# A two-block graph network: a maximum moved ahead on VectorE, an addition cut in three and moved ahead on GpSimd

### What does this kernel compute?

```python
# block 1, twice per graph
u = where(upper, h @ m_left.T, h @ m_right.T) / sqrt(384)
e = exp(u) * adj
ctx = (e / (e.sum(-1) + 1e-10)) @ (h @ W_lin.T + b_lin)
h = relu((ctx - mean) / (std + 1e-3) * a + b)
x1 = layernorm(x + h)
# block 2: 12 heads of 32 features, masked by adj
scores = q @ k.T / sqrt(32) + beta * adj      # -9e15 where adj == 0
out = layernorm(x1 + concat(softmax(scores) @ v))
```

### What does the change do?

On VectorE, `heads(8)` stands ahead of `mask_exponentials(1)` and `project(1, 4)` instead of behind them. On GpSimd, `add_x1` works on one third of the columns at a time, each as soon as VectorE has read that third of the values, and the three parts stand ahead of `roots(0)`. `z_ready` counts three per graph, and `out_stats` waits for all three. The last graph's addition after the loop is cut in the same way.

```diff
--- before.py
+++ after.py
@@ -60,7 +60,7 @@
     "e_hi1": SC, "e_lo1": SC, "c_ready": SC * LAYERS, "var_ready": LAYERS + 1,
     "t_ready": SC, "h_hi": DC, "h_lo": DC, "rows_shifted": 1, "y_ready": 1, "row_stats": SC * LAYERS, "stats_ready": 1, "x1_ready": 1,
     "masked_ready": 1, "amask_ready": 1, "x1t_lo": 2, "qk_lo": DC, "v_ready": SC, "max_done": HEADS,
-    "pt_dve": len(PT_ON_VECTOR), "recip_ready": DC, "pv_read": DC, "z_ready": 1, "x1_kept": 1, "stats2_ready": 1, "var2_ready": 1, "out_ready": 1,
+    "pt_dve": len(PT_ON_VECTOR), "recip_ready": DC, "pv_read": DC, "z_ready": DC, "x1_kept": 1, "stats2_ready": 1, "var2_ready": 1, "out_ready": 1,
 
     "masks_ready": 1, "e_masked0": SC, "e_lo0": SC, "root_ready": LAYERS + 1, "root2_ready": 1, "xt_lo": 1,
     "var_shifted": 1, "var2_shifted": 1,
@@ -833,7 +833,7 @@
 
             def out_stats(g):
 
-                dve.wait_ge(sig["z_ready"], count("z_ready", g, 1))
+                dve.wait_ge(sig["z_ready"], count("z_ready", g, DC))
                 for i in range(SC):
                     last = nc.vector.bn_stats(stats2[:, i, :], o[:, i, :])
                 last.then_inc(sig["stats2_ready"], 1)
@@ -1125,9 +1125,9 @@
                     heads(7)
                     mask_exponentials(0)
                     mask_scores(1, 1)
+                    heads(8)
                     mask_exponentials(1)
                     project(1, 4)
-                    heads(8)
                     first_weight(8)
                     heads(9)
                     heads(10)
@@ -1221,11 +1221,13 @@
                 nc.gpsimd.tensor_copy(umask[:, 0, P:2 * P], adj_rows[:, 0, P:S])
                 nc.gpsimd.tensor_copy(umask[:, 1, P:2 * P], adjt_rows[:, 1, 0:P]).then_inc(sig["masks_ready"], 1)
 
-            def add_x1(g):
-
+            def add_x1(g, chunk):
+
+                cols = slice(chunk * P, chunk * P + P)
                 pool.wait_ge(sig["x1_kept"], count("x1_kept", g, 1))
-                pool.wait_ge(sig["pv_read"], count("pv_read", g, DC))
-                nc.gpsimd.tensor_tensor(o[:], o[:], new_values[:], ALU.add).then_inc(sig["z_ready"], 1)
+                pool.wait_ge(sig["pv_read"], count("pv_read", g, chunk + 1))
+                nc.gpsimd.tensor_tensor(o[:, :, cols], o[:, :, cols], new_values[:, :, cols], ALU.add)\
+                    .then_inc(sig["z_ready"], 1)
 
             def keep_x1(g):
 
@@ -1266,9 +1268,11 @@
                 if gat:
                     inverse_root(mv, root, t, "var_ready", LAYERS + 1, "var_shifted", "root_ready")
                 mask_exponentials()
+                if older:
+                    for chunk in range(DC):
+                        add_x1(t - 1, chunk)
                 roots(0)
                 if older:
-                    add_x1(t - 1)
                     last_root(t - 1)
                     normalise_out(t - 1)
                 if gnn and more:
@@ -1282,7 +1286,8 @@
             split_x(0)
             masks(0)
             bodies(pool, body)
-            add_x1(B - 1)
+            for chunk in range(DC):
+                add_x1(B - 1, chunk)
             last_root(B - 1)
             normalise_out(B - 1)
```

### Where does the old version spend its time?

How to read it: one execution, slowest core, us unless ns; L and a number is a source line. 1 busy time by engine, 2 the same in 40 slices (tenths; PEclk the granted TensorE clock), 3 DMA queues, 4 the chain that set the end, 5 groups by cost and what they waited for, 6 DMA issues and landing times.

```text
span 1820.0 us, 45420 instructions
## 1 busy us (share of the span) xinstructions
PE 1728.5 (95%) x13338; PEld 1639.8 (90%) x13338; DVE 1413.7 (78%) x4333; ACT 993.4 (55%) x2828; POOL 553.0 (30%) x710
## 2 busy tenths in 40 slices
PE   7999999999999999999999999999999999999975
PEld 7999999999999999999999999999999999999963
DVE  4878777878777878777878777878777878778863
ACT  3356555556555556555556555556555556555554
POOL 2223233233233233233233233233233233233212
PEclk8999999999999999999999999999999999999987
DMA  5123332223332223332223322223332223332212
GB/s 177 44 66 85 81 84 61 70 68 83 81 84 61 69 69 84 81 81 62 69 70 85 81 78 63 70 69 85 81 78 63 70 70 85 81 78 62 69 43 68
DMA packets 132123, 136.74 MB, mean 75 GB/s; under 512 B 21632, under 2 KB 119680, under 8 KB 132096
## 3 DMA queue, kind: packets, MB, share of 16 engines
q1 hardware_dynamic: 132096, 136.41, 28.2%
HBM read 48.24 MB, written 12.58 MB: 33 GB/s over the span
## 4 chain that ended last, share of the span: by engine, by line
PE 75%; DVE 14%; issue 6%; ACT 2%; DVEq 1%; POOL 0%; DMA 0%; POOLq 0%; SPq 0%; ACTq 0%
PE psum L363 19%; PE psum L365 18%; PE psum L364 18%; PE psum L397 7%; PE psum L413 5%; PE psum L534 4%; DVE scores_sb L1053 2%; DVE u_sb L892 2%; DVE scale_sb L940 2%; DVE u_sb L906 2%; PE psum L489 2%; PE psum L502 1%; DVE e_hi_sb L910 1%; PE psum L422 1%; DVE c_sb L949 1%
## 5 line engine op out<-in xcount | busy, mean ns | idle before, releaser
L722 ACT ACTIVATE probs_sb<-scores_sb,neg_max_sb 128x256 f32<-128x256 f32 x768 | 381.6, 499 | 161.2 <-DVE neg_max_sb L1053 161.2
L1053 DVE CUSTOM_DVE_ANT_0 scores_sb<-psum,amask_sb 128x256 f32<-128x256 f32 x768 | 288.7, 419 | 100.7 <-PE psum L534 82.2
L363 PE MATMUL psum<-act_hi_sb,w_hi_sb 128*128 128x256 f32 x1152 | 334.3, 290 | 5.8 <-DVE w_lo_sb L850 5.2
L364 PE MATMUL psum<-act_lo_sb,w_hi_sb 128*128 128x256 f32 x1152 | 326.4, 283 | 0.0
L365 PE MATMUL psum<-act_hi_sb,w_lo_sb 128*128 128x256 f32 x1152 | 326.3, 283 | 0.0
L397 PE MATMUL psum<-ident_sb,probs_sb 128*128 128x128 f32 x1536 | 227.6, 277 | 46.9 <-DVE neg_max_sb L1053 42.3
L397 PEld LDWEIGHTS psum<-ident_sb,probs_sb 128*128 128x128 f32 x1536 | 175.4, 141 | 66.3 <-DVE neg_max_sb L1053 47.2
L363 PEld LDWEIGHTS psum<-act_hi_sb,w_hi_sb 128*128 128x128 f32 x1152 | 220.9, 192 | 6.2 <-issue 6.2
L364 PEld LDWEIGHTS psum<-act_lo_sb,w_hi_sb 128*128 128x128 f32 x1152 | 221.3, 192 | 0.0
L365 PEld LDWEIGHTS psum<-act_hi_sb,w_lo_sb 128*128 128x128 f32 x1152 | 221.0, 192 | 0.0
L711 ACT ACTIVATE qk_sb<-psum,bqk_col_sb 128x256 fp32r<-128x256 f32 x192 | 80.8, 472 | 223.5 <-PE psum L365 223.5
(11 more groups left out here) (112 smaller groups left out, 4473.3 us busy)
## 6 DMA issues: line engine op xcount, KB each, us to landing
qk_stack_sb<-qk_sb SPq DMA_DIRECT2D x1152, 64.0 KB, 2.0
xt_raw_sb<-xt SPq DMA_DIRECT2D x32, 384.0 KB, 3.4
x_rows_sb<-x SPq DMA_DIRECT2D x32, 384.0 KB, 3.1
out<-o_sb SPq DMA_DIRECT2D x32, 384.0 KB, 2.7
adj_rows_sb<-adj SPq DMA_DIRECT2D x32, 256.0 KB, 2.6
adjt_rows_sb<-adjt SPq DMA_DIRECT2D x32, 256.0 KB, 2.6
scores_sb<-w_gnn SPq DMA_DIRECT2D x2, 576.0 KB, 7.1
probs_sb<-w_gnn SPq DMA_DIRECT2D x2, 576.0 KB, 8.7
```

What stands on the lines that cost most here:

```text
L363: nc.tensor.matmul(dst, a_hi, b_hi, start=first, stop=False)
L364: nc.tensor.matmul(dst, a_hi, b_lo, start=False, stop=False)
L722: last = nc.scalar.activation(probs[:, k % 3, i, :], scores[:, k % 3, i, :], ACT.Exp, bias=neg_max[:, k, i:i + 1], scale=-1.0, accum_out=p ...
L1053: last = nc.vector.tensor_tensor_reduce(out=scores[:, h % 3, i, :], in0=ring("qk", h)[:, i * S:(i + 1) * S], in1=amask[:, i, :], scale=-1. ...
```

### What were the times without the change?

| what | value |
|---|---|
| time, median of 3 | 1819.94 us |
| the profiled execution: its time / its span | 1821.76 us / 1820.0 us |
| TensorE matmul busy | 1728.5 us (95%) |
| VectorE busy | 1413.7 us (78%) |
| ScalarE busy | 993.4 us (55%) |
| GpSimd busy | 553.0 us (30%) |
| mean granted TensorE clock | 0.987 of full |
| chain that ended last | PE 75%, DVE 14%, issue 6%, ACT 2% |

### Faster or slower?

The kernel now needs 1.5% less time.

The changed kernel takes 1791.86 us, the median of four runs (1790.39 to 1797.8), against 1819.56 us before: ratio 0.9853, 95% interval 0.983 to 0.9876, 27.7 us less. The profiled execution is the longest of the four, 1797.8 us, with a span of 1796.1 us; TensorE's matmuls are busy for 96% of it, VectorE 78%, at a mean granted clock of 0.987 as before. The chain that ended last is PE 74%, SPq (the DMA queue's issues) 11%, DVE 5%, issue 4%, DMA 2%, POOL 2%.

The account below looks back on a forecast made before the run. TensorE was taken to bound the kernel, 95% busy. The maximum's net 0.84 us and the addition's 0.22, together 1.05, were capped at about 1.0 us a graph: 31 us over 31 graphs, giving 1789 us, range 1780 to 1807.

Parts of the forecast that it names:

- the addition: GpSimd's addition in three earlier pieces: VectorE's scale falls from 1.08 to 0.16 us, and TensorE's 0.22 us wait goes.
- The maximum's wait: TensorE's 1.04 us wait ahead of head 7's transposes, for head 8's maximum on VectorE, goes; net 0.84 us a graph.
- The new wait ahead of the context product: VectorE's steps start 0.5 us later, so the context product, otherwise ready at 927.04, must wait until about 927.4.
- the rival: VectorE's postponed subtraction waits out GpSimd's 1.83 us split; context product 1.3 us late, net 1.1 a graph, 1854 us; slower 0.06.
- the ceiling: Next graph's first product needs GpSimd's split, ending at 928.91 behind a late-issued load; about 1.0 us a graph at most.
- The graph taken as typical: A steady graph of 54.4 us, where TensorE stands 1.04 us for head 8's maximum and 0.22 before the hidden-state transposes.

### Why was the prediction right in its total, and where its steps missed?

The prediction was 1789 us: 0.84 us a graph for the maximum and 0.22 for the addition, cut to 1.0 us by the next graph's split of x, over 31 graphs. Measured were 1791.86 us, within its range of 1780 to 1807. The direction came out by the mechanism. The size came out in part by luck, as errors of opposite sign met: an ordinary graph became 0.65 us shorter and not 1.0, and three graphs of the profiled execution lost some 8.5 us together, but 0.27 us a graph came from longer waits in 13 graphs of the kernel before, which the sum did not have.

**Main cause of the outcome.** The change takes away TensorE's wait for head 8's maximum (42.3 us in the trace before, 1.7 after) and the hold of VectorE's small scale operation by GpSimd's addition (1.08 us to 0.15). A hold means here that an operation of VectorE stands until a running one of GpSimd has ended. The two parts do not add. The change saves 27.7 us. The addition cut and moved alone saved 18 (1797.1 us against 1815.3), which leaves some 9 for the maximum on top of it; but the maximum moved alone cost 48 (1863.1 against 1815.3). What decides the sign is which begins first: VectorE's cast and subtraction of the second layer's exponential, or GpSimd's cast and subtraction of the next graph's x, its split. The maximum puts VectorE's two 0.5 us later. With it alone VectorE's subtraction, held by the split, lasted 1.99 us instead of 0.42 in 25 of 32 graphs, and TensorE waited 62.4 us for VectorE's next step, the split of the linear product. The addition moved ahead brings VectorE there sooner: with it alone VectorE's subtraction began 0.17 to 0.66 us ahead of GpSimd's cast, where before it lay from 0.19 ahead to 0.32 behind. With GpSimd's two operations cut to 4 columns the maximum alone took 1794.6 us against 1816.2.

**The maximum's wait** was to go, and went. Its net worth of 0.84 us a graph was right where nothing holds VectorE: with most of GpSimd's split left out, the maximum alone took a graph without a hold from 54.39 to 53.57 us, 0.82 less.

**The new wait ahead of the context product** was put at about 0.3 us a graph, from VectorE's durations alone. Where VectorE's subtraction begins before GpSimd's cast it measured 0.18 us. In 18 of 32 graphs the cast came first (in the last graph the copy of x1), the subtraction lasted 0.93 to 1.05 us, and the wait was 0.7 to 0.8; in three it was 2.4. In this the step failed: the sum took GpSimd's cast and subtraction for a limit on the next graph's start, and let them touch VectorE only in the rival. What it cost is another matter: graphs with the wait of 0.7 to 0.8 lasted 53.6 to 53.8 us, and those with 0.18 lasted 53.7, for the reason given under the ceiling. Only the three long ones lost time.

**The rival** was that VectorE's subtraction slides under GpSimd's 1.83 us operation and the run becomes slower, by 1.1 us a graph. The mechanism was real: it made the maximum moved alone slower, and it worked in three graphs of the change's profiled execution. They were followed by intervals of 57.21, 55.72 and 56.83 us from cast to cast where the others are about 53.75, some 8.5 us in all. Two points were wrong in it. VectorE's subtraction need not begin behind GpSimd's second operation by itself, which would take 0.7 us more than the 0.5 of the maximum: it is enough that GpSimd's cast begins before VectorE's own cast, which then ends just behind the start of GpSimd's second operation. And the price left out the clock. With the maximum alone such a graph lasted 55.7 us while the granted clock stayed at 1.00, 1.3 us above the 54.39 of an undisturbed graph before, and so near the forecast; but behind 14 of these 25 waits the granted clock fell to 0.50 for 3.4 us, and the graph lasted 57.2. In the change it fell at two of the three. Why it falls at some of these waits and not at others, no run here shows.

On this, the Trainium skill, "SBUF — State Buffer", section "Who interferes with whom", says that VectorE and GpSimd share one pair of ports, that an operation of VectorE with two SBUF inputs contends with one of GpSimd that reads SBUF, and that the later one blocks for the whole of the other. The trace agrees, in both orders: 0.42 us became 1.99 behind GpSimd's subtraction, and GpSimd's cast took 1.05 instead of 0.82 us where VectorE's subtraction was first. The same section of the Trainium skill lets a single-source cast of VectorE contend in its two-port modes. The trace fits that too: the cast went from 0.29 to 0.97 us behind GpSimd's cast. That section of the Trainium skill exempts an operation with one SBUF input outside those modes. Here the linear split, from PSUM and SBUF, kept its 0.54 us under GpSimd's 1.89.

**The addition** was priced at 0.22 us a graph, the idle time that TensorE's matmul row shows ahead of the hidden-state transposes. Alone it shortened a graph from 54.66 to 53.97 us and the run by 18 us. Of these 0.69 us, 0.27 are holds that it took away (54.66 in the mean against 54.39 with most of the split left out), and the other 0.42 fit the wait itself, which the matmul row shows too short. The timeline of the kernel before shows the weight loads and the matmuls of the same transposes:

```profile
904.38 0.31 PEld L489 LDWEIGHTS psum<-ident_sb,c_sb 128*128 128x128 f32 x3 [0.54 <-DVE c_sb L949]
904.38 0.44 PE L489 MATMUL psum<-ident_sb,c_sb 128*128 128x128 f32 x2 [0.22 <-DVE c_sb L949]
```

The weight loads stood 0.54 us, the matmuls by their modelled ends 0.22. So the mechanism was right, and the term was about half of what the part was worth.

**The graph taken as typical** was one of 54.4 us without a hold. 13 graphs before had one, with TensorE's wait for the maximum at 1.54 to 1.71 us instead of 1.04, which the mean of 42.3 over 33 already said. That these went is the 0.27 us a graph which the sum did not have.

**The ceiling** was about 1.0 us a graph, because the next graph's first product needs GpSimd's split, which waits for a load that the DMA queue issues late. The mechanism was right, and its term was too large: a graph without a hold went from 54.39 us to 53.74, and so 0.65 us was the most. In three such graphs in a row (530 to 660 us) the chain that ended last leaves TensorE, runs through the 36 issues of the DMA queue ahead of the load, the store, the load and both operations of the split, and only then comes back to TensorE. Part of it, start and us, ahead of the product that begins at 596.98 us:

```profile
589.24 0.41 SPq L313
589.91 3.57 DMA xt_raw_sb<-xt
593.78 1.03 POOL act_hi_sb L1187
594.89 1.85 POOL act_lo_sb L1189
```

The queue has 11% of that chain over the whole run, and had nothing in the kernel before. In the graphs with the wait of 0.7 to 0.8 us the chain goes by VectorE's hold instead, and they come out as long; the two limits do not add. With most of the split left out both are gone: a graph lasts 53.16 us, and the change saves 46 us instead of 28. Putting the load one place sooner in the queue did not give this room back, since the holds then made the kernel slower, 1849.4 us.

### What carries over to other kernels?

Where two engines can hold each other, moving a step is priced by whom its neighbours then meet: read the start of both engines' operations side by side, over many graphs, and not only the wait that is to go. A hold moves on in a chain, since the operation that was held arrives late and meets the next one. Two small moves can need each other, so each is tried alone before its worth is told. And a long wait of TensorE can cost more than its length: compare the granted clock and the matmuls' busy time behind it too.

### What was not expected of the hardware?

The order of two starts a few hundredths of a microsecond apart decides. In the kernel before, a graph whose GpSimd cast begins 0.02 us behind VectorE's subtraction lasts 54.40 us, and one whose cast begins 0.01 us ahead of it 55.06. In the changed kernel a GpSimd cast that begins 0.02 us behind VectorE's own cast leaves TensorE a wait of 0.69 us, and one that begins 0.01 us ahead of it 2.42; the same kernel does both from one graph to the next. GpSimd's cast begins when a load lands, and the load stands in the queue behind 36 issues that take 23.4 us. This is the DMA queue's timeline in the kernel after:

```profile
888.09 23.38 SPq L300 DMA_DIRECT2D qk_stack_sb<-qk_sb  x36
911.70 0.41 SPq L313 DMA_DIRECT2D out<-o_sb  x1
912.37 0.40 SPq L285 DMA_DIRECT2D xt_raw_sb<-xt  x1
```

So the order of two issues in that queue moved the time by 3%, from a ratio of 0.9853 to 1.0182: the 0.67 us between them were enough to put VectorE's operations behind GpSimd's.
